# An mLSTM stage of a fused decoder layer with its steps in another order, the head variance a step earlier, the inverse root by Newton steps on VectorE, and the rotary angles in the last steps

## The diff under test

Eight DMAs that spread rows of `ex` over partitions move from the block before into this one, one pair a batch, each with its semaphore. The head variance of batch k is computed at the end of step k and no longer in step k+1. Its inverse root, a power on GpSimd before, becomes a seed from the bit pattern and three Newton steps on VectorE. LayerNorm's normalisation moves from GpSimd to VectorE. The angles move from the first step to the last two, into a tile of the mLSTM products, and their sine to the end of ScalarE's list. TensorE's, ScalarE's and VectorE's lists stand in a new order. The diff is cut to its core.

```diff
+ROOT_SEED = 1597463007.0
...
...
                 sp.wait_ge(first_rows, 1)
                 for blk in range(TPB):
                     flat_rows(sp, eR, Mr, 0, blk, m_in)
-                sp.wait_ge(ex_done, 1)
-                for b in range(B):
-                    for hh in range(2):
-                        src = ex[32 * b + HALF * hh:32 * b + HALF * hh + HALF, 3, :]
-                        sp.dma_start(scr[:, b, hh, :], src.unsqueeze(1).to_broadcast([HALF, M_DH, P])
-                                     ).then_inc(scr_in, 16)
 
...
+def spread_rows(sp, scr, ex, b, scr_in):
+    for hh in range(M_HEADS // HALF):
+        src = ex[32 * b + HALF * hh:32 * b + HALF * hh + HALF, 3, :]
+        sp.dma_start(scr[:, b, hh, :], src.unsqueeze(1).to_broadcast([HALF, M_DH, P])).then_inc(scr_in[b], 16)
+
...
-    TAIL = 9
+    TAIL = 21
...
-        half_a = FC // 2
-        ang = a[:, 0:half_a, :].rearrange("p f s -> p (f s)").rearrange("p (t r) -> p t r", r=ROT)
-        turns = a[:, half_a:FC, :].rearrange("p f s -> p (f s)").rearrange("p (t r) -> p t r", r=ROT)
+        ang = C[:, 0, :, :].rearrange("p h s -> p (h s)").rearrange("p (t r) -> p t r", r=ROT)
+        turns = C[:, 1, :, :].rearrange("p h s -> p (h s)").rearrange("p (t r) -> p t r", r=ROT)
...
         with nc.Block() as block:
             @block.sync
             def _(sp):
+                spread_rows(sp, scr, ex, 0, scr_in)
                 load_attention(sp)
                 for b in range(1, B):
+                    spread_rows(sp, scr, ex, b, scr_in)
                     for blk in range(TPB):
                         sp.wait_ge(decay_done, UNITS * (b - 1) + HH * blk + HH)
...
-                def ln_normalise(b, n):
-                    pool.wait_ge(rstd_done[n], b + 1)
-                    wait_for(pool, turned[n], b)
-                    for tt in range(TPB):
-                        pool.tensor_scalar(ln[:, n, tt, :], X[:, b * TPB + tt, :], mv[:, n, tt, 0:1],
-                                           rstd[:, n, tt:tt + 1], ALU.subtract, ALU.mult).then_inc(ln_done[n], 1)
-
-                def variance_eps(b):
-                    pool.wait_ge(var_done, b + 1)
-                    pool.tensor_scalar(hve[:, :], vsum[:, :], 1.0 / M_DH, EPS, ALU.mult,
-                                       ALU.add).then_inc(hve_done, 1)
-
-                def rsqrt_heads(b, tt):
-                    here = slice(tt * M_HEADS, (tt + 1) * M_HEADS)
-                    pool.wait_ge(hve_done, b + 1)
-                    pool.tensor_tensor(rs[:, here], hve[:, here], const[:, C_NEGHALF:C_NEGHALF + M_HEADS],
-                                       ALU.pow).then_inc(rs_done, 1)
-
                 def mask(b, u):
                     pool.wait_ge(exp_done, UNITS * b + u + 1)
...
-                    pool.wait_ge(scr_in, 16 * B * HH)
+                    pool.wait_ge(scr_in[b], 16 * HH)
...
-                    if ffn:
-                        variance_eps(k - 1)
-                        rsqrt_heads(k - 1, 0)
-                    if heads:
                         mask(k, 1)
                     if ffn:
-                        rsqrt_heads(k - 1, 1)
+                        rsqrt_ln(k - 1, 0)
                     if heads:
                         mask(k, 2)
-                    if ffn:
-                        rsqrt_ln(k - 1, 0)
-                        ln_normalise(k - 1, 0)
                     if rest:
                         rsqrt_ln(k - 2, 1)
-                        ln_normalise(k - 2, 1)
                     if heads:
                         mask(k, 3)
...
                 def body(k, heads, ffn, rest):
                     if heads:
                         exponential(k, 0)
-                    if ffn:
-                        square(k - 1)
-                    if heads:
                         exponential(k, 1)
                         copy_pv(k, 0)
+                        copy_num(k, 0)
                         exponential(k, 2)
-                        copy_num(k, 0)
                         copy_pv(k, 1)
+                        copy_num(k, 1)
                         exponential(k, 3)
-                        copy_num(k, 1)
-                    if not ffn and not rest:
-                        act.wait_ge(arg_ready, 2)
-                        act.activation(sc[:, :, :, :], sc[:, :, :, :], ACT.Sin)
                     if ffn:
                         copy_ln(k - 1, 0)
-                    if rest:
-                        copy_ln(k - 2, 1)
                     if heads:
                         copy_pv(k, 2)
                     if ffn:
                         round_up(k - 1, 0)
+                    if rest:
+                        copy_ln(k - 2, 1)
                     if heads:
                         copy_num(k, 2)
-                    if ffn:
-                        round_up(k - 1, 1)
-                        gelu(k - 1, 0)
-                    if heads:
                         copy_pv(k, 3)
                     if ffn:
-                        round_up(k - 1, 2)
-                        gelu(k - 1, 1)
+                        gelu(k - 1, 0)
+                        round_up(k - 1, 1)
                     if heads:
                         copy_num(k, 3)
+                        square(k)
                     if ffn:
+                        gelu(k - 1, 1)
+                        round_up(k - 1, 2)
+                        gelu(k - 1, 2)
                         round_up(k - 1, 3)
-                        gelu(k - 1, 2)
                         gelu(k - 1, 3)
+                    if k == B + 1:
+                        act.wait_ge(arg_ready, 2)
+                        act.activation(sc[:, :, :, :], sc[:, :, :, :], ACT.Sin)
 
                 steps(body)
...
                     dve.wait_ge(step, TAIL * b + 6)
-                    dve.tensor_tensor(vsum[:, :], vsum[:, :], rd2[:, :], ALU.mult).then_inc(var_done, 1)
+                    dve.tensor_tensor(vsum[:, :], vsum[:, :], rd2[:, :], ALU.mult).then_inc(step, 1)
+                    dve.wait_ge(step, TAIL * b + 7)
+                    dve.tensor_scalar(hve[:, :], vsum[:, :], 1.0 / M_DH, EPS, ALU.mult, ALU.add).then_inc(step, 1)
+
+                def inverse_root(b):
+                    dve.wait_ge(step, TAIL * b + 8)
+                    dve.tensor_scalar(rs[:, :].bitcast(I32), hve[:, :].bitcast(I32), -0.5, ROOT_SEED, ALU.mult,
+                                      ALU.add).then_inc(step, 1)
+                    for i in range(3):
+                        dve.wait_ge(step, TAIL * b + 9 + 3 * i)
+                        dve.scalar_tensor_tensor(out=slope[:, :], in0=rs[:, :], scalar=-0.5, in1=rs[:, :],
+                                                 op0=ALU.mult, op1=ALU.mult).then_inc(step, 1)
+                        dve.wait_ge(step, TAIL * b + 10 + 3 * i)
+                        dve.tensor_tensor(slope[:, :], slope[:, :], hve[:, :], ALU.mult).then_inc(step, 1)
+                        dve.wait_ge(step, TAIL * b + 11 + 3 * i)
+                        dve.scalar_tensor_tensor(out=rs[:, :], in0=slope[:, :], scalar=1.5, in1=rs[:, :],
+                                                 op0=ALU.add, op1=ALU.mult).then_inc(step, 1)
 
                 def add_heads(b):
-                    dve.wait_ge(rs_done, TPB * b + TPB)
+                    dve.wait_ge(step, TAIL * b + 18)
                     dve.tensor_tensor(fac[:, :], rs[:, :], rden[:, :, :].rearrange("p t h -> p (t h)"),
                                       ALU.mult).then_inc(step, 1)
-                    dve.wait_ge(step, TAIL * b + 7)
+                    dve.wait_ge(step, TAIL * b + 19)
                     dve.tensor_tensor(sq[:, :, :], num[:, b % 2, :, :, 0:M_DH].rearrange("p t h d -> p (t h) d"),
                                       fac[:, :].unsqueeze(2).to_broadcast([P, ROWS, M_DH]), ALU.mult).then_inc(step, 1)
-                    dve.wait_ge(step, TAIL * b + 8)
+                    dve.wait_ge(step, TAIL * b + 20)
                     dve.tensor_tensor(hn, hn, scale_row[:, :].unsqueeze(1).to_broadcast([P, TPB, D]),
                                       ALU.mult).then_inc(step, 1)
-                    dve.wait_ge(step, TAIL * b + 9)
+                    dve.wait_ge(step, TAIL * b + 21)
                     dve.tensor_tensor(X[:, b * TPB:(b + 1) * TPB, :], X[:, b * TPB:(b + 1) * TPB, :], hn,
                                       ALU.add).then_inc(x_done[0], 1)
...
+                def ln_normalise(b, n):
+                    dve.wait_ge(rstd_done[n], b + 1)
+                    wait_for(dve, turned[n], b)
+                    for tt in range(TPB):
+                        dve.tensor_scalar(ln[:, n, tt, :], X[:, b * TPB + tt, :], mv[:, n, tt, 0:1],
+                                          rstd[:, n, tt:tt + 1], ALU.subtract, ALU.mult).then_inc(ln_done[n], 1)
+
...
                                                  op0=ALU.mult, op1=ALU.add).then_inc(x_done[1], 1)
 
-                def angles(k):
```

(122 more changed lines are left out.)

## The computation

```python
# mLSTM, per head, from the gates ig, fg and their cumulated log-sigmoid
D = exp(log_D - max_log_D)                       # causal decay, 256 x 256
C = (q @ k.T) / sqrt(16) * D
normalizer = maximum(abs(C.sum(-1)), exp(-max_log_D))
h = (C / (normalizer + 1e-6)) @ v
hn = (h - h.mean(-1)) * rsqrt(h.var(-1) + 1e-6) * ln_scale
x = x + tanh(g_xattn[0]) * hn                    # gated residual
# feed-forward (layernorm without weights)
hid = layernorm(x) @ W1.T                        # 256 -> 1024
act = gelu(clip(round(hid / 0.1), -32768, 32767) * 0.1)
x = x + tanh(g_ffn[0]) * (act @ W2.T)                 # 1024 -> 256
# the grouped-query attention after it needs layernorm(x),
# and cos and sin of position * inv_freq for 16 tiles of 128 positions
```

## Where the time went without the edit

| | before |
|---|---|
| median of 3 runs | 856.75 us |
| lowest and highest | 852.55 and 858.47 us |
| the profiled execution | 856.64 us |
| its span in the profile | 854.9 us |
| mean granted TensorE clock | 0.887 |
| busy in the span | PE 82%, VectorE 59%, ScalarE 44%, GpSimd 40% |

### Its profile

One profiled execution on the slowest core, in us unless ns is written; L12 is line 12 of the kernel. 1 busy time (PEld: TensorE's weight loads), 2 busy tenths in 40 slices (PEclk: granted clock), 3 DMA queues, 4 the chain that ended last, 5 costly groups with the idle time before them and its releaser, 6 DMA issues. The chain is left out here.

```text
span 854.9 us, 11206 instructions
## 1 busy us (share of the span) xinstructions
PE 700.8 (82%) x3521; PEld 499.5 (58%) x3521; DVE 507.3 (59%) x1148; ACT 378.2 (44%) x773; POOL 340.6 (40%) x464
## 2 busy tenths in 40 slices
PE   0346888975757899999999989999989997269996
PEld 0222364644623577775788756877758886236663
DVE  2666424343058688875978848788688864213332
ACT  0312342522215566664666746666566662011110
POOL 4221637565266334551434704336334421302222
PEclk9755578988868799999999998999999998569998
DMA  8050000000056000000000000000000004922222
GB/s 263 29 173 2 2 2 2 1 1 0 1 177 241 2 1 1 1 1 13 1 1 1 1 16 0 0 1 0 1 0 1 2 1 142 310 67 43 45 47 28
DMA packets 26083, 34.58 MB, mean 40 GB/s; under 512 B 3279, under 2 KB 20175, under 8 KB 25679
## 3 DMA queue, kind: packets, MB, share of 16 engines
q1 hardware_dynamic: 21723, 29.58, 10.3%
q0 software_dynamic: 2544, 3.02, 2.4%
q10 hardware_dynamic: 1760, 1.32, 0.5%
HBM read 29.19 MB, written 6.17 MB: 41 GB/s over the span
## 5 line engine op out<-in xcount | busy, mean ns | idle before, releaser
L1117 POOL TENSOR_SCALAR c_probs<-c_probs,c_inv 128x512 f32<-128x512 f32 x128 | 88.8, 694 | 248.3 <-DVE c_inv L1271 247.7
L1163 ACT ACTIVATE c_probs<-c_sps,c_bias,c_scale 128x512 f32<-128x512 f32 x128 | 99.5, 777 | 110.9 <-DVE c_bias L1266 110.2
L1259 DVE TENSOR_REDUCE c_nmax<-c_sps 128x1 f32<-128x512 f32 x128 | 87.9, 687 | 59.8 <-PE c_sps L1433 56.4
L1457 PE MATMUL c_ops<-c_PTh,c_Vh 128*128 128x256 f32 x256 | 91.2, 356 | 4.6 <-DVE c_PTl L1276 2.6
L1276 DVE TENSOR_TENSOR c_PTl<-c_tps,c_PTh 128x512 fp32r<-128x512 f32 x128 | 87.6, 684 | 7.4 <-ACT c_PTh L1168 7.0
L1442 PE MATMUL c_tps<-const,c_probs 128*128 128x128 f32 x512 | 77.2, 273 | 0.0
L1168 ACT ACTIVATE c_PTh<-c_tps 128x512 fp32r<-128x512 f32 x128 | 75.5, 590 | 2.8 <-PE c_tps L1442 2.4
L1433 PE MATMUL c_sps<-c_KTh,c_qTh 128*128 128x512 f32 x128 | 71.2, 556 | 5.8 <-DVE c_KTl L1288 2.8
L1472 PE MATMUL c_wps<-wo,c_attnT 128*128 128x256 f32 x256 | 75.4, 380 | 0.0
L1457 PE MATMUL c_ops<-c_PTh,c_Vl 128*128 128x256 f32 x256 | 72.1, 281 | 0.0
L1457 PE MATMUL c_ops<-c_PTl,c_Vh 128*128 128x256 f32 x256 | 71.9, 281 | 0.0
(11 more groups left out here) (238 smaller groups left out, 1487.8 us busy)
## 6 DMA issues: line engine op xcount, KB each, us to landing
shared<-in_gate SPq DMA_DIRECT2D x8, 512.0 KB, 10.0
up<-in_up SPq DMA_DIRECT2D x8, 512.0 KB, 7.3
down<-in_down SPq DMA_DIRECT2D x8, 512.0 KB, 9.0
wq<-in_wqT SPq DMA_DIRECT2D x1, 2048.0 KB, 10.0
wo<-in_woT SPq DMA_DIRECT2D x1, 2048.0 KB, 8.8
sorted_x<-in_zero SPq DMA_DIRECT2D x1, 1927.5 KB, 15.2
g_xs<-sorted_x SPq DMA_DIRECT2D x15, 128.5 KB, 2.1
X<-in_x SPq DMA_DIRECT2D x1, 1024.0 KB, 7.7
```

Source lines behind the costliest of these rows:

```text
L1117: pool.tensor_scalar(probs[:, i % 3, :], probs[:, i % 3, :], inv[:, i:i + 1], 1.0, ALU.mult, ALU.mult).then_inc(normed, 1)
L1163: act.activation(probs[:, i % 3, :], sps[:, i % 2, :], ACT.Exp, bias=bias[:, i:i + 1], scale=scale[:, i:i + 1], accum_out=total[:, i:i + 1 ...
L1259: dve.tensor_reduce(nmax[:, i:i + 1], sps[:, i % 2, :], AX.X, ALU.max, negate=True).then_inc(max_done, 1)
L1457: last = pe.matmul(ops[:, 0, 0:2 * P], v[:, k, kv * HD:(kv + 1) * HD], pt[:, pair % 2, k, :, :].rearrange("p h s -> p (h s)"), start=(k == ...
```

## Measured

New time over old: 0.9692, so faster.

| | before | changed |
|---|---|---|
| median | 856.95 us (4 runs) | 829.28 us (4 runs) |
| lowest and highest | 852.55 and 858.47 us | 826.48 and 833.96 us |
| the profiled execution, and its span | 856.64, 854.9 us | 830.38, 828.7 us |
| mean granted TensorE clock | 0.887 | 0.910 |
| busy: TensorE, VectorE, GpSimd | 700.8, 507.3, 340.6 us | 694.8, 522.2, 300.5 us |

The changed kernel takes 0.9692 of the time of before (95% interval 0.9642 to 0.9741), 27.7 us less by the medians. It was forecast at 829.

The account below looks back on a forecast made before the run. TensorE was taken as busy most of the stage but waiting for VectorE's product and GpSimd's normalised rows. Terms 6 + 9 + 12 + 4 + 1.5 - 3 = 29.5 us, about 28 trusted, gave 829 us, range 816 to 843.

Parts of the forecast that it names:

- The start of the stage: End of the block before: it no longer waits for SyncE to issue eight spreading DMAs; 6 us won.
- The first step: First step of the stage: without angles between VectorE's products, these follow each other at about 5 us; 9 us won.
- The middle three steps: Middle steps: two pows leave GpSimd, masks come earlier, score product is issued sooner; 4 us a step, 12 in all.
- The fifth step: Bare chain: 5.8 us of pow become about 2 on VectorE, normalising leaves GpSimd, angles give some back; 4 us won.
- The end: Stage's end: last normalisation on VectorE wins 1.5 us; the sine behind ScalarE's last copy adds 3 us.

## Looking back

### Why the prediction was right in its sum, and where it was not

The kernel was forecast at 829 us and took 829.28, for 856.95 before. The terms of the start and of the first step came out as sizes, though the work moved out of the first step won nothing in the whole. The terms of the middle steps, the fifth step and the end were too favourable, and a gain behind the stage that was not forecast filled the gap.

The main cause of the measured 27.7 us is work that left the places where the other engines waited for it. The larger part is GpSimd's long operations: the powers (2.9 us each, 23.3 us in the stage) and the LayerNorm normalisation (19.4 us in the stage) stood between its causal masks and ahead of VectorE's factor. With the root alone put back on GpSimd the changed kernel took 850.15 us, 20.9 more, of which 17.7 lie in the stage. With the normalisation alone put back it took 844.45, 15.2 more, but only 5.2 of them lie in the stage (8.7 without its first step, which ran faster by its clock alone); 9.8 lie behind it, where the code is the same. The root alone, in the old kernel, gave 10.5 us, 7.3 of them in the stage. These don't add: each of them alone is enough to hold the step up, and some of each figure is TensorE's clock. The smaller, separate part is the end of the block before, 6.4 us. What the new order of TensorE's list gives without either of them was not run by itself.

TensorE's own time shows where the stage was won. It is busy in the six steps for 143.9 us before and 143.7 after, and its idle time in them went from 51.2 to 38.8 us: 10.5 less in the first step, 0.2 more in the three middle ones, 3.6 less in the fifth and 1.4 more in the last.

Point by point:

- The start of the stage. Forecast: the eight spreading DMAs hold the end of the block before, 6 us. The stage's first matmul moved from 49.52 to 43.17 us, and with the DMAs put back the kernel took 6.4 us more. Right.
- The first step. Forecast: without the angles between the products, 9 us. It went from 37.93 to 27.16 us, 10.8. Right as far as the step goes. But the kernel with the angles put back took 827.85 us, no more than the changed one's 829.28: the whole move is worth nothing. It takes 3.6 us off TensorE's idle time in the stage (42.4 to 38.8), and TensorE's busy time for the same work grows by 6.5 us (137.2 to 143.7), as more of it falls to the lower clock. What the first step wins comes back in three places. The second step is 4.4 us longer than with the angles in the first, at a granted clock of 0.71 for 0.80: in both kernels the clock rises from 1.2 to 2.4 GHz at about 93 to 97 us, and the earlier the work stands, the more of it runs at the lower level. The fifth step is 5.2 us longer and the last 4.9.
- The middle three steps. Forecast 4 us a step, 12 in all; they changed by +1.3, -2.8 and -2.5, 4.0 in all. This is the term that was mis-sized, and its mechanism failed too: earlier masks were to shorten the steps. The 9.8 us that TensorE waited there for VectorE's product before its score matmuls did go, but waits for the gelu (5.1 us for 3.9), for the product before the value matmuls (3.1), for ScalarE's copies (2.9) and for VectorE's copy of the state (2.8) came in their place, and TensorE's idle time in the three steps is 19.0 us for 18.8. The 4.0 us are in its matmuls, which took 88.5 us for 92.7 at a granted clock of 0.71, 0.95 and 0.95 for 0.64, 0.89 and 0.91. The second step grew although its clock was higher: its first product began 5.2 us behind its exponential for 2.3, as the variance and the ten operations of the root stand ahead of it on VectorE. Whether the higher clock came from the change of the waits stays open.
- The fifth step. Forecast 4 us, with the angles giving back "some of it"; it became 2.2 us shorter. Its first part did better than forecast: from the gelu that it is cut at to the first transposes 9.9 us for 15.0. From there to the end of its own last gelu it took 18.6 us for 15.7, where it takes 13.6 with the angles put back. Of these 5.0 us, 2.2 pass ahead of the second transposes: the normalisation that they need stands behind the first angles in VectorE's list. Another 1.1 pass in the matmuls behind them, in part at 1.2 GHz (a granted clock of 0.54 from 195.0 to 197.6 us), and 1.7 in the last three rounds of clip, scaling and gelu, where GpSimd's scaling is slower. The last three clips began within 0.1 us of the value that they needed, so they did not wait for the angles ahead of them.
- GpSimd slows down beside the angles. Its four scaling operations of this step took 1.52, 0.99, 0.99 and 1.53 us there, and 0.62 each with the angles in the first step; a 128x2 addition took 1.28 us for 0.19. I had not reckoned with it.
- The end. Forecast 1.5 us won by the normalisation on VectorE and 3 lost by the sine. The last step became 4.3 us longer: the sine cost its 3.2, the normalisation gave 1.7, and the down product took 10.1 us for 7.2: TensorE had waited 4.8 us ahead of it (2.5 before), and the product's first 5.6 us ran at a granted clock of 0.50.
- Behind the stage. Nothing was forecast; 7.2 us were won there in the profiled execution, 6.9 of them in the attention that follows the stage, whose instructions are the same. In eight profiled kernels the attention took 460 to 461 us and half of the time that it spent at 1.2 GHz: 32.4 us of that before, 18.7 in the changed kernel. Without this luck the forecast would have been 7 us too low.

The middle steps, the fifth and the end ran against the forecast, by 8, 1.8 and 2.8 us; the first step and the clock behind the stage ran for it, by 1.8 and 7.2. The errors nearly cancelled.

The small addition and the first scaling operation of the fifth step's second part, GpSimd's timeline in the changed kernel, and with the angles put back into the first step:

```profile
189.00 1.28 POOL L462 TENSOR_SCALAR f_lve<-f_mv 128x2 f32<-128x2 f32 x1 [5.28 <-DVE f_mv L693]
...
193.48 1.52 POOL L486 TENSOR_SCALAR f_q<-f_q 128x512 f32<-128x512 f32 x1 [1.76 <-DVE f_q L704]
```

```profile
196.64 0.19 POOL L463 TENSOR_SCALAR f_lve<-f_mv 128x2 f32<-128x2 f32 x1 [5.00 <-DVE f_mv L694]
...
199.94 0.62 POOL L487 TENSOR_SCALAR f_q<-f_q 128x512 f32<-128x512 f32 x1 [2.32 <-DVE f_q L705]
```

The Trainium skill, page "SBUF — State Buffer", section "Who interferes with whom", states that VectorE and GpSimd share a pair of SBUF ports as an exclusive lock, taken by VectorE's two-port modes and, against a GpSimd operation that reads SBUF, by its second SBUF input, and that the later one waits until the earlier has ended. The traces agree: the 0.19 us operation became 1.28 us beside a VectorE operation of the angles of 1.22 us that began with it and has two inputs in SBUF.

### What to carry to other kernels

When work moves from a full step into an idle one, ask what its new neighbours wait for: here 16 us of VectorE work put ahead of a normalisation and between the clips, with the sine behind the last copy, cost 10 us in the tail and won 11.7 in the first step, 4.4 of which went again in the second step, at a granted clock of 0.71 for 0.80. A wait that is removed is a gain only if no other takes its place: in the three middle steps 9.8 us of waits for one product went, and TensorE's idle time stayed at 19 us. A long operation on a helper engine is best judged by what stands behind it in that engine's list: 2.9 us of power on GpSimd held masks, factor and product up, and taking it away was worth 10.5 us in the old order and 20.9 in the new, clock included. And read a stage's gain in the stage: of the 26.2 us in the profiles 7.2 came in code that nobody had touched, nearly all of them from the clock.

### What the runs showed of the hardware

- TensorE can stay at 1.2 GHz through a long busy stretch. In the changed kernel it was busy 10.48 of 10.48 us, and 8.82 of the next 10, with a granted clock of 0.50 in both:

```profile
49.52:60.00 10.48, 10.48 (x58) 4.13 (x57) 2.45 (x2) 4.04 (x7) 2.18 (x2) 0.50 0.62 236
60.00:70.00 10.00, 8.82 (x43) 4.38 (x45) 1.65 (x4) 2.23 (x6) 3.78 (x5) 0.50 0.09 15
```

- The same work met the rise at another moment in another kernel. With the normalisation on GpSimd, which changes nothing in the first step, the clock was 0.99 from 58 to 65 us, fell back, and the first step took 23.7 us for 27.2:

```profile
58.00:65.00 7.00, 5.52 (x50) 2.68 (x50) 2.01 (x2) 2.38 (x5) 3.79 (x5) 0.99 0.13 21
```

  The Trainium skill, page "TensorE: Matmul & The Clock Gate", section "Part 1: The HAM clock gate (the "warmup" mystery)", states that the moment of the rise varies from run to run with the gate's phase at the kernel's start. The first step agrees, with 3.5 us between two executions of the same work.
- Time at the lower clock costs half of itself where TensorE is the bound: the attention's length less half of its time at 1.2 GHz is 459.9 to 461.2 us in eight kernels, while that time goes from 14.4 to 33.7. The same page of the Trainium skill, section "HAM oscillation — how this bites in real kernels", reckons its penalty as this half, and the trace agrees. Why one kernel's attention falls to the lower clock more often than another's stays open; the falls stand near the same places in each (around the stage's end, and some 27 to 30, 38, 150 to 154, 262 to 267 and 467 to 475 us behind it), and the changed kernel lacks those at 38 and at 150 to 154.
- GpSimd's power took 2.9 us for 128x16 elements, beside 1.1 us for a mask of 128x1024. Ten VectorE operations on 128x32 did the same root in 2.6 to 2.7 us.
